# A second, earlier slot table for 13 of 39 expert slots, run between the attention's last steps

## The diff under test

The rows of the first five groups fill at least 13 blocks of 128 (2560 rows, less up to 127 in each of 8 experts). These blocks become slots 0 to 12, with a table of their own that is made when the fifth group has its places. Their rows are loaded when the first five groups' scatters have landed. The table of the other 26 slots leaves these blocks out. The slots' pipeline becomes an object that can be advanced by some steps: `BESIDE` says after which attention stages each engine does how many, and the rest follow at the end. The filler ahead of the first slot goes. PSUM banks are handed out in another order, so that the slots' five banks are those that the attention has done with.

```diff
+ROUTED = 5
+FIRST_SLOTS = -(-(ROUTED * S * P - E * (P - 1)) // P)
...
+class Unrolled:
+    def steps(self, n):
+        for i in range(self.i, min(self.i + n, self.count + max(lag for _, lag in self.stages))):
+            if i % LOADED_AT_ONCE == 0:
+                self.experts.load(i, LOADED_AT_ONCE)
+            for stage, lag in self.stages:
+                if 0 <= i - lag < self.count:
+                    stage(i - lag, (i - lag) % 8, (i - lag) // 8)
+            self.i = i + 1
+
+    def rest(self):
+        self.steps(2 * self.count)
...
+        if lo <= FIRST_SLOTS < hi:
+            self.program.wait_ge(*self.slots)
...
+    BESIDE = {
+        "scalar": {("turned_z", 7): 3, ("turned_scores", 10): 1, ("scored", 10): 1},
+        "vector": {("chosen", 7): 2, ("where", 7): 1},
+        "tensor": {("turn_z", 7): 2, ("scores", 10): 1, ("scores_back", 10): 1},
+        "gpsimd": {}}
...
-        pq, pN, pW, pk, pZ, pv, pS, pO = [bank(f"bank{i}") for i in range(8)]
+        pq, pN, pk, pv, pO, pW, pZ, pS = [bank(f"bank{i}") for i in range(8)]
...
+                if part is None and (name, i) in hooks:
+                    hooks[name, i]()
+                if part is None and (name, i) in BESIDE[engine]:
+                    beside[engine](to, BESIDE[engine][name, i])
...
+            beside["sync"](sp)
             tails(sp, mybir.EngineType.SP, range(0, E // 2))
...
-                                            rows[:, s, j, :], None).then_inc(sem["scattered"], 16)
+                                            rows[:, s, j, :], None)\
+                        .then_inc(sem["scattered_first" if j < ROUTED else "scattered"], 16)
...
+                {("chosen", ROUTED): lambda: first_table(dve)})
...
             then(dve.tensor_tensor(tiles[:, :], tiles[:, :], c["offset"], ALU.subtract))
+            then(dve.tensor_tensor(left[:, :], tiles[:, :], taken[:, 0:E], ALU.subtract))
+            beside["vector"](dve, 1)
+            then(dve.tensor_tensor_scan(ends[:, :], left[:, :], zeros[:, :], 0.0, ALU.add, ALU.add))
+            then(dve.scalar_tensor_tensor(jump[:, :], left[:, :], -float(P), onwards[:, :], ALU.mult, ALU.add))
...
+            beside["vector"](dve, 1)
...
+            beside["vector"](dve, 1)
...
+        def first_table(dve):
...
+            dve.wait_ge(*sem.at("first_counts", 1))
+            dve.wait_ge(*sem.at("empty", 3))
+            then(dve.tensor_scalar(over[:, :], pq[:, 0:E], 0.0, None, ALU.add))
+            then(dve.tensor_scalar(blocks[:, :], over[:, :], 7, None, ALU.logical_shift_right))
+            then(dve.tensor_copy(tiles[:, :], blocks[:, :]))
             then(dve.tensor_tensor_scan(ends[:, :], tiles[:, :], zeros[:, :], 0.0, ALU.add, ALU.add))
             then(dve.tensor_scalar(jump[:, :], tiles[:, :], -float(P), float(REGION), ALU.mult, ALU.add))
...
+            then(dve.tensor_scalar(capped[:, 1:], ends[:, :], float(FIRST_SLOTS), None, ALU.min))
+            then(dve.tensor_tensor(taken[:, 0:E], capped[:, 1:], capped[:, 0:E], ALU.subtract))
...
+                {("rank", ROUTED): lambda: first_counts(pe)})
...
+        def first_counts(pe):
+            pe.wait_ge(*sem.at("counts", ROUTED + 1))
+            pe.wait_ge(*sem.at("q_sb", NJ))
+            pe.matmul(pq[:, 0:E], w["ones16"][:, :], chosen[ROUTED % 2][:, 0:E], start=True, stop=True)\
+              .then_inc(sem["first_counts"], 1)
...
-        bases, slots = sem.at("dve", 10), sem.at("dve", 12)
+        bases, slots = sem.at("dve", 11), sem.at("dve", 13)
+        opening = {"bases": sem.at("first_table", 9), "slots": sem.at("first_table", 11),
+                 "landed": [sem.at("scattered_first", 16 * S * ROUTED)] +
+                 ([sem.at("late", 16 * len(late))] if late else [])}
...
-            keep_busy(pe, pO[1], c, 20)
...
-            unrolled(pe, [(turn, 1), (up, 2), (down, 4)], SLOTS, experts)
+            return Unrolled([(turn, 1), (up, 2), (down, 4)], SLOTS, experts)
```

More of the change, by code:

```diff
@@ L62, in apart, with __init__ @@
     engine.nop(nofuse=True)
[L65 to L75, removed]
+class Unrolled:
+    def __init__(self, stages, count, experts):
+        self.stages, self.count, self.experts, self.i = stages, count, experts, 0
+    def steps(self, n):
[8 more added lines that the diff above has]
+        self.steps(2 * self.count)
 def straight(stages, count, buffers, sooner=(), between=()):
@@ L112, with __init__ @@
 class Experts:
-    def __init__(self, nc, w, engine, lags):
-        self.nc, self.w, self.engine, self.lags = nc, w, engine, lags
+    def __init__(self, nc, w, program, engine, lags, slots):
+        self.nc, self.w, self.program, self.engine, self.lags, self.slots = nc, w, program, engine, lags, slots
         self.of_slot, self.loaded = {}, 0
@@ L260, in load_phase, with attention_phase @@
                 "rest": rest}
-def attention_phase(nc, ctx, c, w, dram, tag, earlier, late, begun, group_ready, fore, idle_before):
+def attention_phase(nc, ctx, c, w, dram, tag, earlier, late, begun, group_ready, fore, idle_before, beside):
     SB = S * P
@@ L311, in attention_phase @@
                     "z zT zT_sb scored best tied ranked first empty chosen counts rank rank_sb placed where scattered "
-                    "all all_sb tail_rows dve")
+                    "all all_sb tail_rows dve scattered_first first_counts first_table")
         rows = w["rows"][:, :].rearrange("p (s j c) -> p s j c", s=S, c=ROW)
@@ L337, in attention_phase @@
         expert, offset = sb("expert", [P, SLOTS]), sb("offset", [P, SLOTS])
+        capped, taken = sb("capped", [P, E + 1]), sb("taken", [P, E + 1])
+        left, onwards, at_slot = sb("left", [P, E]), sb("onwards", [P, E]), sb("at_slot", [P, SLOTS])
         def scores_of(i):
@@ L353, in moment, with run @@
             return w["moments"][:, :].rearrange("p (s j two) -> p s j two", s=S, two=2)[:, :, groups(k), which]
-        def run(stages, order, part, engine):
+        def run(stages, order, part, engine, to, hooks):
             for name, i in (sequence(order) if part is None else [part]):
@@ L410, in of @@
                                             bass.IndirectOffsetOnAxis(ap=where[:, j * S + s:j * S + s + 1], axis=0),
-                                            rows[:, s, j, :], None).then_inc(sem["scattered"], 16)
+                                            rows[:, s, j, :], None)\
+                        .then_inc(sem["scattered_first" if j < ROUTED else "scattered"], 16)
                 return of
             run({"with_bias": with_bias, "second": second, "scatter0": scatter(0), "scatter1": scatter(1),
-                 "scatter2": scatter(2), "scatter3": scatter(3)}, POOL_ORDER, None, "gpsimd")
+                 "scatter2": scatter(2), "scatter3": scatter(3)}, POOL_ORDER, None, "gpsimd", pool, {})
         def vector(dve, part=None):
@@ L423, in vector @@
                 dve.memset(zeros[:, :], 0.0).then_inc(sem["empty"], 1)
+                dve.memset(capped[:, 0:1], 0.0).then_inc(sem["empty"], 1)
+                dve.memset(taken[:, E:], 0.0).then_inc(sem["empty"], 1)
             def products(j, u, r):
@@ L545, in count @@
                 after(dve, sem, "rank", j)
+                if j == ROUTED + 1:
+                    dve.wait_ge(*sem.at("first_counts", 1))
                 with nc.allow_low_precision(reason="counts of at most NT rows are exact in bf16"):
@@ L566, in vector @@
                  "counts": count, "place": place_of, "where": row_of,
[L567 removed]
+                 "means": lambda k, u, r: means(k)(dve)}, DVE_ORDER, part, "vector", dve,
+                {("chosen", ROUTED): lambda: first_table(dve)})
             if part is not None:
@@ L578, in vector @@
             by_e = "p (t e) -> p t e"
+            rest = SLOTS - FIRST_SLOTS
+            passed_r, jumped_r = passed[:, 0:rest * E], jumped[:, 0:rest * E]
             dve.wait_ge(*sem.at("all_sb", 1))
-            dve.wait_ge(*sem.at("empty", 1))
+            dve.wait_ge(*sem.at("empty", 3))
             dve.tensor_copy(w["tail"][:, :], total[:, :]).then_inc(sem["tail_rows"], 1)
@@ L585, in vector @@
             then(dve.tensor_tensor(tiles[:, :], tiles[:, :], c["offset"], ALU.subtract))
+            then(dve.tensor_tensor(left[:, :], tiles[:, :], taken[:, 0:E], ALU.subtract))
+            beside["vector"](dve, 1)
+            then(dve.tensor_tensor_scan(ends[:, :], left[:, :], zeros[:, :], 0.0, ALU.add, ALU.add))
+            then(dve.scalar_tensor_tensor(jump[:, :], left[:, :], -float(P), onwards[:, :], ALU.mult, ALU.add))
+            then(dve.tensor_tensor(passed_r.rearrange(by_e, e=E), bcast_last(c["slot"][:, 0:rest], E),
+                                   bcast_mid(ends[:, :], rest), ALU.is_ge))
@@ new lines, in vector @@
+            beside["vector"](dve, 1)
+            then(dve.tensor_tensor(jumped_r.rearrange(by_e, e=E), passed_r.rearrange(by_e, e=E),
+                                   bcast_mid(jump[:, :], rest), ALU.mult))
```

(122 more changed lines are left out.)

4 lines of the change are left out of this document (2 added, 2 removed).

## What the kernel has to compute

```python
def _L0_ffn_ref(x, ...):
    y = _layer_norm(x + _mha(x, Wqkv, bqkv, Wo, bo), g1, be1)   # attends over the 4 sequences at each position
    z = _layer_norm(y + _moe(y, Wg, W1, b1, W2, b2), g2, be2)
    return z

def _moe(x, Wg, W1, b1, W2, b2):
    xf = x.reshape(S * B, D)
    idx = jnp.argmax(xf @ Wg.T, axis=-1)                         # one of 8 experts
    for e in range(E):
        m = (idx == e)[:, None].astype(xf.dtype)
        out = out + m * (relu(xf @ W1[e] + b1[e]) @ W2[e] + b2[e])

x = x + 0.5 * _L0_ffn_ref(_layernorm(x), ...)
x = x + _L0_attn_ref(_layernorm(x), ...)
x = x + 0.5 * _L0_ffn_ref(_layernorm(x), ...)
```

## The kernel as it stood

| | us |
|---|---|
| measured, median of 3 runs (lowest, highest) | 548.48 (545.65, 549.55) |
| the profiled execution | 544.92 |
| its span in the profile | 543.1 |
| TensorE busy | 464.3 (85%) |
| VectorE busy | 444.5 (82%) |
| ScalarE busy | 365.1 (67%) |
| GpSimd busy | 300.9 (55%) |

### One profiled run, no edit

How to read it: one execution, slowest core, us unless ns; L and a number is a source line. 1 busy time by engine, 2 the same in 40 slices (tenths; PEclk the granted TensorE clock), 3 DMA queues, 4 the chain that set the end, 5 groups by cost and what they waited for, 6 DMA issues and landing times.

```text
span 543.1 us, 14114 instructions
## 1 busy us (share of the span) xinstructions
PE 464.3 (85%) x3576; PEld 369.8 (68%) x3576; DVE 444.5 (82%) x1467; ACT 365.1 (67%) x1139; POOL 300.9 (55%) x306
## 2 busy tenths in 40 slices
PE   5599997389999956899989999969999728999994
PEld 4377665179999954465555666547767518999994
DVE  5989996518889964699999999979999652888985
ACT  5357665339999945777776677456766534999993
POOL 1321775623444454999888989613276571345444
PEclk9889999679999996999999999999999957999998
DMA  9800121273333115000000000000011237334311
GB/s 296 353 18 3 50 70 70 97 223 88 104 102 102 36 40 155 2 2 1 1 2 1 2 2 1 2 1 2 2 61 61 74 107 221 86 103 105 95 36 35
DMA packets 27037, 38.17 MB, mean 70 GB/s; under 512 B 4192, under 2 KB 22624, under 8 KB 26432
## 3 DMA queue, kind: packets, MB, share of 16 engines
q1 hardware_dynamic: 20560, 21.58, 13.5%
q0 software_dynamic: 5568, 13.64, 7.1%
q10 hardware_dynamic: 832, 2.05, 1.3%
HBM read 23.63 MB, written 16.69 MB: 74 GB/s over the span
## 4 chain that ended last, share of the span: by engine, by line
PE 34%; DVE 12%; issue 7%; ACT 5%; POOL 1%; DVEq 0%; DMA 0%; ACTq 0%; POOLq 0%
PE e_h L932 6%; PE e_o L943 6%; DVE a_prod L431 2%; PE la_bank_sumB L1310 2%; PE la_bank_sumA L1310 2%; PE la_bank_qkv L1319 2%; PE la_bank_sumC L1310 2%; DVE la_prod L1108 2%; PE la_bank_cross L1346 2%; PE e_o L99 1%; ACT a_n L618 1%; PE la_bank_out L1357 1%; PE a_bank L779 1%; DVE a_stats L496 1%; PE la_bank_out L1358 1%
## 5 line engine op out<-in xcount | busy, mean ns | idle before, releaser
L409 POOL DMA_INDIRECT rows_sorted<-w_rows,a_where x64 | 61.9, 967 | 53.5 <-DVE a_where L559 38.5
L932 PE MATMUL e_h<-e_yT,e_w 128*128 128x128 f32 x624 | 82.6, 275 | 0.0
L943 PE MATMUL e_o<-w_w,e_hT 128*128 x624 | 82.3, 275 | 0.0
L932 PEld LDWEIGHTS e_h<-e_yT,e_w 128*128 128x128 f32 x624 | 75.8, 192 | 0.0
L943 PEld LDWEIGHTS e_o<-w_w,e_hT 128*128 128x128 f32 x624 | 75.8, 192 | 0.0
L1193 POOL TENSOR_TENSOR la_kv<-la_relu,w_values 128x1152 f32<-128x1152 f32 x32 | 69.5, 2174 | 7.3 <-ACT la_relu L1262 7.3
L959 DVE TENSOR_TENSOR e_hb<-e_h,w_late 128x512 f32<-128x512 f32 x78 | 54.0, 692 | 22.0 <-PE e_h L932 21.3
L873 POOL DMA_INDIRECT rows_x<-e_out,e_rows x39 | 37.4, 958 | 52.4 <-DVE e_out L995 51.8
L873 POOL DMA_INDIRECT out<-e_out,e_rows x39 | 37.4, 959 | 52.1 <-DVE e_out L995 48.2
L889 ACT ACTIVATE e_w<-w_w 128x512 f32 x78 | 48.0, 615 | 10.9 <-DVE w_expert L596 9.7
L900 ACT ACTIVATE e_hT<-e_hb 128x512 f32<-128x512 f32 x78 | 48.6, 623 | 3.0 <-DVE e_hb L959 2.1
(11 more groups left out here) (155 smaller groups left out, 1205.4 us busy)
## 6 DMA issues: line engine op xcount, KB each, us to landing
e_rows<-rows_sorted SPq DMA_DIRECT2D x78, 130.0 KB, 2.3
w_w<-in_w SPq DMA_DIRECT2D x2, 2048.0 KB, 12.4
w_rows<-in_x SPq DMA_DIRECT2D x8, 256.0 KB, 5.4
w_rows<-rows_x SPq DMA_DIRECT2D x7, 256.0 KB, 4.7
rows_sorted<-in_tails ACTq DMA_DIRECT2D x8, 130.0 KB, 4.3
rows_sorted<-in_tails SPq DMA_DIRECT2D x8, 130.0 KB, 4.0
rows_sorted<-w_rows,a_where POOLq DMA_INDIRECT x64
rows_sorted<-in_tails SPq DMA_DIRECT2D x1, 910.0 KB, 5.6
```

The costliest lines, as they stand in the source:

```text
L409: pool.indirect_dma_start(dram["sorted"], bass.IndirectOffsetOnAxis(ap=where[:, j * S + s:j * S + s + 1], axis=0), rows[:, s, j, :], None) ...
L932: last = pe.matmul(pH[u % 2][:, k * P:(k + 1) * P], w1[u % 2][:, k * P:(k + 1) * P], yT[u % 4][:, :], start=True, stop=True)
L943: last = pe.matmul(pO[u % 2][:, 0:D], hT[u % 2][:, k * P:(k + 1) * P], w["w2"][:, bass.ds(e * DF + k * D, D)], start=False, stop=(k == NC ...
```

## A guess before measuring

One dependent chain from the attention's last steps to the first expert slot was taken as the bound. Per layer 11.5 - 6 + 3 = 8.5 us, less about 2: 13 to 14 us in all, so 535 us (527 to 543).

## On the chip

New time over old: 0.9849, so faster.

The changed kernel took 537.94 us (median of 4 runs, 537.04 to 540.98), the kernel before 547.49 us (median of 4). The ratio is 0.9849, with a 95% interval of 0.9813 to 0.9885: 1.5% faster.

The account below looks back on a forecast made before the run.

Parts of the forecast that it names:

- the 11.5 us that TensorE lost: Second layer, total count (444.13 us) to first expert transpose on data (455.63 us): TensorE does only filler, 11.5 us.
- a charge for a later total count: End of the attention: early table and expert work make the total count come about 6 us late, near 450 us.
- 1.8 for the early table: After the fifth group's choice: 16 dependent VectorE operations, estimated 4 us, 3.03 us idle there; about 1.8 us shows.
- about 4 for slot steps in the chain: Expert work inside the attention's last chain (weight copy, turns, two ups, two biases) pushes it by about 4 us more.
- The gain of a layer: Each layer: 8.5 us, less about 2 us, so 6.5 to 7 us; 13 to 14 us in all.
- 3 us for two slots half done: After the total count: two slots' turns and ups, already done up to the pipeline's fill, credit 3 us a layer.
- 2 us for clock and table: Per layer, about 2 us lost: TensorE still at granted clock 0.50, rest of the table shares VectorE with the slots.
- The rival: Expert steps in in-order streams stall the attention's chain a round trip each, about 12 us a layer: about 556 us; 0.05.

## Review

### Why the prediction was right

**Main cause.** The kernel became 1.5% faster because 13 slots' rows are loaded before the last groups' scatters have landed, so that the stretch in which TensorE has neither attention nor slots to work on becomes shorter. With these loads put behind all scatters again (no slot steps between the attention's stages in either kernel), the kernel took 556.1 us and not 540.7, and each layer 8.3 and 7.4 us more. The early loads with the early table, without any slot steps between the attention's stages, give 540.7 us, so that most of the gain over 547.5 is theirs. The kernel with late loads also has the shorter second table, no filler and the other order of the PSUM banks, so the gain does not come from these.

**What was right.** The forecast of 535 us (527 to 543) against a measured 537.9 rested on the 11.5 us that TensorE lost between the total count (the matmul that counts each expert's rows) and the first slot, in both layers, and on a charge for a later total count. That charge was forecast as 6 us a layer, 1.8 for the early table and about 4 for slot steps in the chain. It measured 5.3 and 4.7: 1.7 and 1.4 for the table (without the steps) and 3.6 and 3.3 for the steps. The 1.8 does not follow from the two numbers beside it: 4 us of table less 3.03 us in which VectorE was idle leave 1.0. That it came close to the measured 1.7 and 1.4 is luck.

**What was too large.** The gain of a layer was forecast as 6.5 to 7 us and measured 3.8 and 4.4; the time lies in the range because the range is wide. The term that was mis-sized is the way from the total count to the last slot's up: by the prediction 11.5 us, plus 3 us for two slots half done, less 2 us for clock and table, that is 12.5 us shorter. It became 9.1 us shorter in both layers. The prediction had no term for ScalarE's four DMA issues, which fill the regions' ends and start about 0.69 us apart. Before the change they hid: ScalarE's next work waited for the slot table anyway, which was done at 448.6 us in the second layer:

```profile
445.48 2.60 ACTq L375 DMA_DIRECT2D rows_sorted<-in_tails  x4
...
449.56 0.63 ACT L889 ACTIVATE e_w<-w_w 128x512 f32 x1 [5.00 <-DVE w_expert L596]
```

After the change the first slot's ReLU stands right behind them in ScalarE's order, and ScalarE was held 3.36 us ahead of it in the second layer and 3.62 in the first. With the fills issued by SyncE this way is another 2.0 and 1.7 us shorter; with all eight on ScalarE it is 3.8 and 2.9 us longer than with four, and the kernel took 548.0 us, 10 us more than the changed kernel, of which about 4 us lie in the stretch between the layers, where these edits change nothing. So these issues take about half of the missing 3.4 us.

**The credit for slots half done.** The 3 us were not there. With the fills on SyncE, a kernel that starts the slots only behind the total count has layers 1.7 and 0.9 us shorter than one with steps between the attention's stages. In the changed kernel the first three ups came early (14.2, 13.1 and 8.7 us in the first layer, against the kernel before), but they delayed the total count and waited afterwards, so that from the ninth up on every slot was 3.7 us early. Work put early into an in-order stream brought no more than its place in the slowest engine's order allowed.

One more place where the early slots wait is the eighth up. It comes 2.7 and 2.8 us behind the seventh in the changed kernel and 3.4 and 3.2 us with the fills on SyncE, but 2.0 us in the two kernels that start the slots behind the total count and load them early. In the second layer of the changed kernel TensorE waits 0.67 us there for VectorE's bias, which stands in VectorE's order behind the second table, whose last operation is the first line here:

```profile
459.53 0.18 DVE L630 CAST w_expert<-a_expert 128x26 int32<-128x26 f32 x1
...
461.33 0.69 DVE L1055 TENSOR_TENSOR e_hb<-e_h,w_late 128x512 f32<-128x512 f32 x1
...
462.17 1.13 PE L1028 MATMUL e_h<-e_yT,e_w 128*128 128x128 f32 x8 [0.67 <-DVE e_hb L1055]
```

So the early slots run into the table of the others, 0.7 to 0.8 us a layer here and 1.2 to 1.4 with the fills on SyncE. This is read from the order of the lines; no run tried it by itself.

**The rival.** The way in which it could have ended slower, a whole round trip of stall for each step in the attention's chain, did not happen: the steps cost 3.6 and 3.3 us a layer, not 12.

**What stays open.** The price of TensorE at 1.2 GHz as a whole was not measured. One place has a number: with the fills on SyncE TensorE does not wait between the third and the fourth up, yet they lie 3.7 and 3.9 us apart and not 2.0, so by an estimate from these gaps the clock takes 1.7 to 1.9 us a layer there; in the changed kernel a part of that passes while TensorE waits for ScalarE. Filler matmuls in the tail did not hold the clock (0.54 from 435 to 440 us); where one up ran at 2.4 GHz (1.12 us and not 1.94), the next came only 0.3 us nearer to the total count, with ScalarE's issues still in front. How the missing 3.4 us divide beyond ScalarE's half stays open.

### What to carry to other kernels

When a wait is taken away, look at what stood in the shadow of that wait on each in-order engine: four DMA issues on ScalarE cost nothing while a table was being made, and about 2 us a layer once the first slot's work stood behind them. Put such issues on an engine that has nothing to compute. Starting the later stage early paid here by the wait that it removed (the landing of the last scatters), and hardly by the steps squeezed into the earlier stage's chain: 1.1 and 0.6 us a layer with ScalarE's issues in place, and a loss of 1.7 and 0.9 us without them.

### What the runs showed of the hardware

A DMA issue holds ScalarE: 0.52 to 0.54 us in the chain of waits, about 0.69 us from one to the next, and no activation runs meanwhile. The Trainium skill, page "DMA: Bandwidth & Descriptors", section "Issuing engines are not separate DMA queues", says that issuing from several engines saves only the sequencer's time, "usually small relative to the DMA itself". The trace agrees (0.54 us for an issue, 4.2 us from issue to landing, medians of ScalarE's fills), yet the time counted: four issues held ScalarE 2.6 us just ahead of work that TensorE waited for, and with eight in place of four the layers took 3.6 and 3.2 us more.

The granted clock in the stretch between the layers differed between profiled runs whose code there is the same. With the filler in the attention's tail it was 1.00 in every window from 30 us behind the first layer's last up on, and the stretch took 237.5 us; with the fills on SyncE it was 0.92 and 0.93 in two windows of 20 us, and the stretch took 242.8 us. The clock is not all of it: without steps and with the fills on SyncE it was 1.00 as well, and the stretch took 239.9 us. A difference of 2 us in whole time between two such kernels says little; the stretch of the edit says more.
